# Another order of a tile's slot on every engine in the local-attention layers, with split matmul groups and two buffers of shifted input

### What is the reference?

```python
def attn_layer(x, Wqkv, qs, ksc, Wo):         # 16 heads of 64, windows of 32
    q, k, v = heads(x @ Wqkv)
    q, k = l2norm(q) * qs, l2norm(k) * ksc
    q = q * cos * scale + rotate_half(q) * sin * scale
    k = k * cos / scale + rotate_half(k) * sin / scale
    # each window of 32 queries sees its own and the previous window of keys
    attn = softmax(where(mask, -max, 8 * einsum('bhwie,bhwje->bhwij', q, k)))
    return merge_heads(einsum('bhwij,bhwje->bhwie', attn, v)) @ Wo

def ffn_layer(x, g, bln, W1, b1, W2, b2):     # inner size 341
    xn = layernorm(x) * g + bln
    a, gate = split(xn @ W1 + b1)
    return a * gelu(gate) @ W2 + b2

for i in range(6):
    x = attn_layer(shift_tokens(x), ...) + x
    x = ffn_layer(shift_tokens(x), ...) + x
```

### What does the change do?

Every engine gets another order within the slot, and the last slot of a batch has an order of its own. The values are computed at the end of a slot, into banks 6 and 7. The transposed keys go to banks 4 and 5. The output matmuls are split by head pairs (0 to 3, 4 to 7) around the transposes of the keys, where they were split by head parity around the values; within a half they now alternate between partitions 0 to 63 and 64 to 127. The feed-forward chain (moments to sum) lies in the last slot, with the mask and scores of tile 6 at its end, so that the slot of tile 2 has none of its own. The shifted input `XS` has two buffers, by the parity of the batch.

```diff
--- before.py
+++ after.py
...
-    GATE = [bank(6), bank(4), bank(4)]
-    LIN = [bank(7), bank(5), bank(5)]
+    GATE = [bank(4), bank(6), bank(4)]
+    LIN = [bank(5), bank(7), bank(5)]
...
-    XS = sb("XS", [128, SEQ + 1])
+    XS = [sb(f"XS{i}", [128, SEQ + 1]) for i in range(2)]
...
-        def vals(it, t, par):
+        def vals(it, xp, t, par):
             j = t % TT
-            tile(pe, "sq", it, t, 1)
-            tile(pe, "rq", it, t)
             for m in range(2):
                 for r in range(2):
-                    last = pe.matmul(bank(C_AT + m)[64 * r:64 * r + 64, :], XS[:, 128 * j + 64 * m:128 * j + 64 * m + 64],
+                    last = pe.matmul(bank(D_AT + m)[64 * r:64 * r + 64, :], XS[(xp + t // TT) % 2][:, 128 * j + 64 * m:128 * j + 64 * m + 64],
                                      WQKV[par][:, 2 * INNER + 512 * r:2 * INNER + 512 * r + 512], start=True, stop=True)
             last.then_inc(done("v"), 1)
...
         def turn_keys(it, t):
             tile(pe, "nr", it, t)
+            tile(pe, "sq", it, t + 1, 1)
+            tile(pe, "rq", it, t + 1)
+            for p in range(PAIRS):
+                last = pe.transpose(bank(C_AT + p // 4)[:, 128 * (p % 4):128 * (p % 4) + 128],
+                                    ROT[t % 2][:, 1, 128 * p:128 * p + 128], ident)
+            last.then_inc(done("kt"), 1)
+
+        def mask(it, t):
             tile(pe, "sq", it, t + 1)
             tile(pe, "rk", it, t + 1)
-            for p in range(PAIRS):
-                last = pe.transpose(bank(S_AT + p // 4)[:, 128 * (p % 4):128 * (p % 4) + 128],
-                                    ROT[t % 2][:, 1, 128 * p:128 * p + 128], ident)
-            last.then_inc(done("kt"), 1)
-
-        def scores(it, t):
+            for r in range(2):
+                pe.matmul(bank(S_AT + r), identb, MASKB[:, min(t % TT, 1), :], start=True, stop=True)
+
+        def scores(it, t, half):
             j = t % TT
-            tile(pe, "qc", it, t)
-            tile(pe, "kc", it, t)
-            for r in range(2):
-                pe.matmul(bank(S_AT + r), identb, MASKB[:, min(j, 1), :], start=True, stop=True)
-            for p in range(PAIRS):
+            if half == 0:
+                tile(pe, "qc", it, t)
+                tile(pe, "kc", it, t)
+                alone(pe)
+            for p in range(4 * half, 4 * half + 4):
                 for r in range(2):
                     rows = slice(64 * r, 64 * r + 64)
                     for w in range(4):
                         last = pe.matmul(bank(S_AT + r)[32 * w:32 * w + 32, 64 * p:64 * p + 64], QT[rows, p, 32 * w:32 * w + 32],
                                          KT[rows, p, 128 * j + 32 * w:128 * j + 32 * w + 64], start=False, stop=True,
                                          skip_group_check=True)
-            last.then_inc(done("sc"), 1)
+            if half:
+                last.then_inc(done("sc"), 1)
 
         def turn_probabilities(it, t):
             tile(pe, "ex", it, t)
+            tile(pe, "vc", it, t + 1)
             if t % TT == 2:
...
-            rows = slice(64 * half, 64 * half + 64)
-            for p in range(PAIRS):
-                for w in range(4):
-                    g = 4 * j + w
-                    v = VA[rows, g // 2 + 1, 64 * p:64 * p + 64] if g % 2 else VB[rows, g // 2, 64 * p:64 * p + 64]
-                    last = pe.matmul(bank(O_AT + half)[32 * w:32 * w + 32, 64 * p:64 * p + 64], PT[rows, p, 32 * w:32 * w + 32], v,
-                                     start=True, stop=True)
+            for p in range(4 * half, 4 * half + 4):
+                for r in range(2):
+                    rows = slice(64 * r, 64 * r + 64)
+                    for w in range(4):
+                        g = 4 * j + w
+                        v = VA[rows, g // 2 + 1, 64 * p:64 * p + 64] if g % 2 else VB[rows, g // 2, 64 * p:64 * p + 64]
+                        last = pe.matmul(bank(O_AT + r)[32 * w:32 * w + 32, 64 * p:64 * p + 64], PT[rows, p, 32 * w:32 * w + 32], v,
+                                         start=True, stop=True)
             if half:
...
+        def slot(it, xp, t, par, ahead, first=False):
+            queries(it, xp, t + 2, ahead)
+            if not first:
+                turn_outputs(it, t - 1)
+            keys(it, xp, t + 2, ahead)
+            turn_probabilities(it, t)
+            if not first:
+                project_out(it, t - 1, par)
+            turn_queries(it, t + 1)
+            outputs(it, t, 0)
+            turn_keys(it, t + 1)
+            outputs(it, t, 1)
+            tile(pe, "qc", it, t + 1)
+            vals(it, xp, t + 2, ahead)
+
+        def last_slot(it, xp, par, ahead, feed=True):
+            mask(it, 5)
+            queries(it, xp, 7, ahead)
+            scores(it, 5, 0)
+            scores(it, 5, 1)
+            turn_outputs(it, 4)
+            project_out(it, 4, ahead)
+            turn_probabilities(it, 5)
+            keys(it, xp, 7, ahead)
+            turn_queries(it, 6)
+            outputs(it, 5, 0)
+            turn_keys(it, 6)
+            if feed:
+                turn_normal(it)
+            outputs(it, 5, 1)
+            tile(pe, "qc", it, 6)
+            if feed:
                 wait(pe, "xn1", it)
...
+            vals(it, xp, 7, ahead)
+            if feed:
                 widen(it, par, 0)
                 widen(it, par, 1)
...
+            mask(it, 6)
+            if feed:
                 widen(it, par, 2)
...
+            scores(it, 6, 0)
+            tile(pe, "vc", it, 7)
+            if feed:
+                wait(pe, "hid", it, 2)
+            transpose_x(it + 2)
+            scores(it, 6, 1)
+            if feed:
+                narrow(it, par)
+
+        def all_scores(it, t):
+            mask(it, t)
+            scores(it, t, 0)
+            scores(it, t, 1)
 
...
+        def body(it, xp, par, ahead):
+            slot(it, xp, 2, par, ahead)
+            for t in (3, 4):
+                all_scores(it, t)
+                slot(it, xp, t, par, ahead)
+            last_slot(it, xp, par, ahead)
...
-            act.activation(XS[0:64, 0:SEQ], XAT[0:64, :], ACT.Copy).then_inc(done("xs"), 1)
+            tile(act, "v", it, -5)
+            act.activation(XS[xp][0:64, 0:SEQ], XAT[0:64, :], ACT.Copy).then_inc(done("xs"), 1)
...
-            tile(act, "ss", it, t - 1, i + 1)
+            tile(act, "ss", it, t - 1)
...
+        def slot(it, t, first=False):
             roots(it, t + 1)
+            squares(it, t + 2, 0)
             exps(it, t)
...
+            if not first:
+                copy_outputs(it, t - 1)
             copy_probabilities(it, t)
             squares(it, t + 2, 1)
+            copy_queries(it, t + 1)
+            copy_keys(it, t + 1)
             copy_values(it, t + 2)
...
+
+        def last_slot(it, xp, par, feed=True):
+            roots(it, 6)
+            squares(it, 7, 0)
+            copy_outputs(it, 4)
+            exps(it, 5)
+            copy_probabilities(it, 5)
+            copy_queries(it, 6)
+            squares(it, 7, 1)
+            copy_keys(it, 6)
+            if feed:
+                load_table(2)
+            copy_values(it, 7)
+            if feed:
                 gelus(it, par, 0)
                 gelus(it, par, 1)
...
                 gelus(it, par, 2)
...
+            shift_low(it + 2, xp)
 
...
+        def slot(it, t, ahead, first=False):
+            straight(it, t + 2, 0, ahead)
+            sums(it, t)
+            crossed(it, t + 2, 0, ahead)
+            if not first:
+                residual(it, t - 1)
+            inverse_sums(it, t)
+            straight(it, t + 2, 1, ahead)
+            square_sums(it, t + 2, 1)
+            crossed(it, t + 2, 1, ahead)
+            square_sums(it, t + 2, 0)
+            inverse_squares(it, t + 2)
+            normalise(it, t)
+
+        def last_slot(it, xp, par, ahead, feed=True):
+            maxima(it, 5)
+            straight(it, 7, 0, ahead)
+            if feed:
+                moments(it)
+            crossed(it, 7, 0, ahead)
+            residual(it, 4)
+            sums(it, 5)
+            if feed:
+                normal(it)
                 scaled(it, par)
...
+            square_sums(it, 7, 0)
+            straight(it, 7, 1, ahead)
+            crossed(it, 7, 1, ahead)
+            inverse_sums(it, 5)
+            if feed:
                 hidden(it, par, 0)
                 hidden(it, par, 1)
...
+            square_sums(it, 7, 1)
+            if feed:
                 hidden(it, par, 2)
...
+            normalise(it, 5)
+            inverse_squares(it, 7)
+            shift_high(it + 2, xp)
+            maxima(it, 6)
+            if feed:
+                sum_out(it)
 
...
+        def slot(it, t):
             scale(it, t + 1, 0)
             scale(it, t + 1, 1)
+            rotate(it, t + 2, 1)
             rotate(it, t + 2, 0)
...
+
+        def last_slot(it, par, feed=True):
+            scale(it, 6, 0)
+            scale(it, 6, 1)
+            if feed:
```

(139 more changed lines are left out.)

41 lines of the change are left out of this document (8 added, 33 removed).

### Where does the old version spend its time?

How to read it: one execution, slowest core, us unless ns; L and a number is a source line. 1 busy time by engine, 2 the same in 40 slices (tenths; PEclk the granted TensorE clock), 3 DMA queues, 4 the chain that set the end, 5 groups by cost and what they waited for, 6 DMA issues and landing times. The chain is left out here.

```text
span 5761.1 us, 180908 instructions
## 1 busy us (share of the span) xinstructions
PE 5085.2 (88%) x73094; PEld 3139.4 (54%) x73288; DVE 4085.1 (71%) x8121; ACT 3259.5 (57%) x4469; POOL 1909.0 (33%) x1113
## 2 busy tenths in 40 slices
PE   6888898888888789999999999999999999999996
PEld 2344444444444356666666666666666666666664
DVE  4566565565655577777777777777777777777776
ACT  3444464444644456666666666666666566666664
POOL 0000000000000054544445444444445444454443
PEclk9989898898988899999999999999999999999998
DMA  2000000000000021112111211112111211121113
GB/s 96 3 7 5 3 5 3 7 5 3 5 3 7 28 68 43 43 46 66 43 44 43 66 42 45 42 44 65 44 43 45 62 43 46 44 62 44 46 43 82
DMA packets 222878, 213.60 MB, mean 37 GB/s; under 512 B 78027, under 2 KB 190942, under 8 KB 220494
## 3 DMA queue, kind: packets, MB, share of 16 engines
q1 hardware_dynamic: 222030, 201.62, 13.8%
HBM read 67.20 MB, written 18.94 MB: 15 GB/s over the span
## 5 line engine op out<-in xcount | busy, mean ns | idle before, releaser
L1542 POOL TENSOR_TENSOR l_ROT<-l_ROT,l_T 128x1024 f32<-128x1024 f32 x392 | 929.4, 2378 | 720.9 <-DVE l_T L1388 709.3
L1548 POOL TENSOR_TENSOR l_ROT<-l_ROT,l_RN 128x1024 f32<-128x1024 f32 x390 | 733.6, 1902 | 844.1 <-ACT l_RN L1315 844.1
L503 ACT ACTIVATE b_PR<-b_SPO,b_NB 128x128 f32<-128x128 f32 (+3 forms) x1024 | 554.9, 559 | 291.1 <-DVE b_NB L625 265.1
L625 DVE CUSTOM_DVE_ANT_0 b_SPO<-banks,b_BIAS 128x128 f32<-128x128 f32 (+3 forms) x1024 | 488.5, 486 | 226.3 <-PE banks L354 139.8
L1266 ACT ACT_TABLE_LOAD x437 | 560.7, 1283 | 11.6 <-issue 3.6
L1164 PEld LDWEIGHTS banks<-l_VB,l_PT 64*32 64x32 f32 x12416 | 363.5, 107 | 332.8 <-issue 332.6
L1382 DVE TENSOR_TENSOR l_ROT<-banks,l_ROPE 128x1024 f32<-128x1024 f32 x392 | 478.9, 1222 | 81.6 <-ACT l_SQ L1276 72.4
L1388 DVE TENSOR_TENSOR l_T<-banks,l_ROPE 128x512 f32<-128x512 f32 x784 | 500.6, 679 | 0.0
L1276 ACT ACTIVATE l_SQ<-banks 128x1024 f32<-128x1024 f32 x392 | 401.0, 1023 | 156.4 <-PE banks L1097 100.3
L365 PE MATMUL banks<-w_ident,b_PR 128*128 128x128 f32 x2560 | 447.2, 291 | 37.2 <-ACT b_PR L503 37.2
L365 PEld LDWEIGHTS banks<-w_ident,b_PR 128*128 128x128 f32 x2560 | 274.0, 141 | 363.8 <-DVE b_PT L225 114.9
(11 more groups left out here) (195 smaller groups left out, 9873.2 us busy)
## 6 DMA issues: line engine op xcount, KB each, us to landing
l_VB<-l_VA SPq DMA_DIRECT2D x784, 128.0 KB, 2.3
l_XA<-scratch_x_work SPq DMA_DIRECT2D x51, 256.0 KB, 2.9
l_XR<-scratch_x_work SPq DMA_DIRECT2D x49, 256.0 KB, 3.4
scratch_x_work<-l_XO SPq DMA_DIRECT2D x48, 256.0 KB, 3.2
l_WQKV<-in_Wqkv SPq DMA_DIRECT2D x7, 1536.0 KB
l_XL<-l_XRES SPq DMA_DIRECT2D x193, 32.0 KB
l_XL<-l_XRES SPq DMA_DIRECT2D x193, 31.8 KB
b_PT<-scratch_ebrow SPq DMA_DIRECT2D x4, 1024.0 KB, 9.5
```

Source lines behind the costliest of these rows:

```text
L503: act.activation(PR[u % NS][:, 0:n], SP_[u % NS][:, 0:n], ACT.Exp, bias=NBI[u % NS][:], scale=-1.0)\
L625: ve.tensor_tensor_reduce(out=SP_[u % NS][:, 0:n], in0=SC[u % NS][:, 0:n], in1=bias, scale=-1.0, scalar=3e38, op0=ALU.add, op1=ALU.min, ac ...
L1542: pool.tensor_tensor(x, x, T2[:, i, :], ALU.add).then_inc(done("ad"), 1)
L1548: pool.tensor_tensor(x, x, RN[:, LH * i:LH * i + LH].unsqueeze(2).broadcast_to([128, LH, LD]), ALU.mult).then_inc(done("nr"), 1)
```

### How fast was the old version?

| | |
|---|---|
| time, median of 3 runs | 5760.11 us (5756.81 to 5764.46) |
| the profiled execution's own time | 5762.94 us |
| its span | 5761.1 us |
| busy in the span: TensorE, VectorE, ScalarE, GpSimd | 88%, 71%, 57%, 33% |
| busy between 2400 and 5600 us (3200 us of the local layers): TensorE | 2974.52 us |
| the same for VectorE, ScalarE, GpSimd | 2490.69, 2030.84, 1548.09 us |
| granted TensorE clock there | 0.99 of full speed |

### What did the forecast say?

The prediction took TensorE to bound the local layers: 2.4 us less idle plus 1.8 us from alternation make 4.2 us a batch step, times 48 is 200 us, giving 5560 us, between 5490 and 5665 in 8 of 10 cases.

### Faster or slower?

The kernel now needs 4.0% less time.

The changed kernel takes 5528.41 us (median of 4 runs, 5526.62 to 5533.46) against 5762.28 us before: 0.9597 of the time, interval 0.9584 to 0.9609, or 234 us less. That is 4.9 us for each of the 48 batch steps.

A forecast was written before the change was run, and what follows sets the result against it.

The forecast's parts named there:

- both causes that it named: Local layers: independent TensorE work between each producer and its consumer, and outputs alternating between the two halves of the partitions.
- Of 5.2 us idle a batch step about 2.4 go: TensorE in the local layers: independent work between producers and consumers removes about 2.4 of 5.2 us idle, after ScalarE's losses.
- The alternation is worth 1.8 us a batch step: Output matmuls: alternating partition halves, as the scores do, saves TensorE 0.45 us a slot, 1.8 us a batch step.
- ScalarE's chain leaves TensorE waiting some 0.5 us in each slot: Each slot: copied values, table loads, squares, exponentials, turned probabilities run in series with TensorE's list, costing some 0.5 us.
- The feed-forward in one slot has chains of its own, another 0.5: Slot holding the feed-forward: its own chains leave TensorE waiting another 0.5 us.
- The way in which it could have ended slower: Last slot's VectorE list becomes a chain growing over 5 us a batch step, alternation gains nothing: about 5810 us; slower 0.09.

### Why was the prediction right, and which of its terms were wrong?

The prediction was 5560 us, 5490 to 5665, faster; measured were 5528.4 us. Direction and range hold, and both causes that it named are real. But the sum came close by luck, through two errors of opposite sign: the alternation of the output matmuls was counted at 86 us and brought 22, the order at some 115 us net and brought 211. (By the prediction's own terms, 0.5 us lost in each of four slots and another 0.5, 2.7 us of the 5.2 us idle would have gone and not 2.4.)

**Main cause: the new order of the slot.** With the new order alone, without the alternation of the output matmuls, the kernel took 5550.9 us: 211 of the 234 us. In a stretch of 3000 us TensorE's idle time fell from 189 to 70 us (some matmul records are missing in the old trace and are counted in). What went are several waits of the old kernel, none of them the greater part: for the copied keys (47 us in these 3000 us, about 17 of which are missing records), for the exponentials (40), halts in the middle of the scores (44 to 6), and for the layer norm, the copied probabilities and the queries' banks (60 together). What came is one wait of 49 us, of the projection in the last slot. The place of the keys is what the new order can't do without. They are transposed before the second half of the outputs and the values, so that 2.8 us of matmuls cover their copy by ScalarE. With the keys transposed at the end of the slot again, and the rest as changed, the kernel took 5783.1 us. Some 100 of these 255 us are waits for the copy; most of the rest are more halts in the middle of groups and a lower granted clock. How the 211 us divide among the single moves was not tried.

**"Of 5.2 us idle a batch step about 2.4 go": too small for the order.** The order alone brought 211 / 48 = 4.4 us a step. Idle time fell from 4.8 us of a step of 75.8 us to 1.7 us of a step of 71.3 us, 3.1 us of the 4.4. The other 1.3 us is busy time, which the prediction put at nothing. Half of it stands at the output projection: its 16 matmuls took 2.14 us a tile before (350.6 us for 2624) and 1.98 us with the new order (343.7 us for 2784). Some is the granted clock, 1.00 against 0.99 of the stretch. The rest was not separated. With the alternation the idle time is 2.7 us a step again, so that as a whole some 2.1 us went.

**"The alternation is worth 1.8 us a batch step" (86 us): the term that failed.** The work did shrink as read from the scores: an output group covers 1.74 us a slot, from 2.20 us, which is the 0.45 us a slot that was counted. But the kernel gained 22 us from it with the new order (5550.9 to 5528.4 us) and 20 us with the old (5760.4 to 5740.8 us). The step that was wrong is that TensorE's busy time is the limit of every slot, so that less work is less time. In the changed kernel it was busy for 96% of the stretch and still not the limit everywhere: the shortest slots stood at 15.0 us with either form, and idle time in 3000 us rose from 70 to 112 us with the alternation. About half of this rise is halts in the middle of the output and score groups (15.7 to 35.6 us in 3100 us), and a third is the keys' matmuls waiting for VectorE (none to 14.7 us). Within the groups, eight small matmuls started every 0.08 us where they use both halves of the partitions, and four every 0.057 us where they use one. The Trainium skill says in "TensorEngine Tiling (Array Packing)", section "Key Properties", that different tiles of the array can load and multiply in parallel. The trace agrees.

**"ScalarE's chain leaves TensorE waiting some 0.5 us in each slot": the wrong engine.** In the ordinary slots of the changed kernel no wait of TensorE for ScalarE is left. The new limit of one of them, from tile 3 to 4, is a loop of VectorE and TensorE: maxima, keys, turned probabilities, projection, residual, and nine more VectorE instructions. In it lies an instruction on 32 numbers a partition that grew from 0.18 to 1.32 us, each time until a rotation that ran on GpSimd beside it had ended. Without that instruction the kernel took 5492.1 us (36 us less, or 30 by the ratios to the old kernel), the slot fell from 15.0 to 14.5 us, and the alternation was worth 51 us in place of 22 (5542.6 to 5492.1 us). Of what is still missing from the 86 us, some 23 us are the halts.

**"The feed-forward in one slot has chains of its own, another 0.5":** the last slot loses about 1.2 us a step, and not to a chain of the feed-forward. The projection there waits for the copied outputs, 51.2 us in 44 batch steps, because nothing lies between their transposes and the projection. The scores of tile 6 between the feed-forward matmuls do cover a wait of the feed-forward: put back into the next slot, they cost 22 us.

**The way in which it could have ended slower,** a chain in the last slot that grows by over 5 us: that slot together with the next one became 1.8 us shorter (40.7 to 38.9 us). The two buffers for the shifted input weren't tried by themselves. In the changed trace both halves of it are written 9 to 10 us after the values' matmuls of the last tile have started (medians), and those take 1.9 us, so a single buffer would have been free as well; this is read from the trace, not shown by a run.

### What carries over to other kernels?

An engine that is busy for 93% of a stretch, or 96%, needn't be the limit: shortening its work pays only in slots where no loop through another engine has the same length. Find the loop by following one slot from an instruction to its next occurrence, and see whether the work that you shorten is in it. When a result goes through a copy by another engine, put independent work of at least the copy's length between producer and consumer: here undoing one such place cost 255 us, more than the whole change had brought, and the one copy that was left uncovered is the largest wait that remains. After moving an instruction, compare its duration with the one before, since it may have got a new neighbour. And before comparing idle time between two traces, compare their counts of matmuls and weight loads: here a record missing in each slot looked like 22 us of waiting in 3000 us.

### What did the runs show of the hardware that was not expected?

- A VectorE instruction from SBUF to SBUF on 128x32 numbers took 1.32 us in place of 0.18 us and ended together with a GpSimd instruction of 2.34 us that had begun before it. The reciprocal right after it, also from SBUF to SBUF, took 0.35 us as before, though GpSimd's second rotation was running. The Trainium skill says in "SBUF — State Buffer", section "SBUF: two separate sides", that VectorE, in certain modes, and GpSimd take a shared pair of ports as an exclusive lock, for a whole instruction. The trace agrees for this instruction: all 145 long ones of 196 ended 0.04 us after the rotation. For the reciprocal no such wait shows.
- TensorE halts in the middle of matmul groups, most often of small ones, while nothing is waited for. From 2000 us on there are 45 such halts over 0.5 us before the change, 35 after, and 80 with the keys turned last, at a median of 1.1 to 1.8 us. With the new order and outputs that don't alternate there are 18, at a median of 0.7 us. All 160 of the first three kernels ended 0.8 to 1.6 us after a packet of the instruction queue had ended, while random moments lie a median of 3.4 to 3.7 us behind one. Loading of instructions is thus the likely cause, and that matmuls which start faster halt more fits it; no run changed the loading to show it.
- The granted clock fell after long stops of TensorE, and not with its idle time as such. Between 2400 and 5400 us it fell to 1.2 GHz 11 times before the change, 2 times after, and 25 times with the keys turned last, and each time a stop of 1.3 to 3.6 us lay just before. These kernels have 25, 5 and 41 stops over 1.5 us. The means over the 3000 us are 0.99, 1.00 and 0.98 of full speed. In the kernel with the keys turned last, 3400 to 3420 us had 0.83, a mean of time at 2.4 GHz and at 1.2 GHz, right after a halt of 2.42 us. Fewer long stops were thus repaid a second time; no run separated this share.
